# Loaded row blocks: one 1 MB transfer for two pairs in place of two of 512 KB

### Which function is being tuned?

```python
def L0(e_in, adj, ...):                       # e_in (5120, 64), adj (5120, 5120)
    e = par * (diag[:, None] * e_in @ W) + e_in       # W, par by users and items
    h = adj @ (adj.T @ e)
    return layernorm_affine(h) + e_in

def L1(X, t, Wt, B, W1, b1, W2, b2):          # Wt is adj
    h = tanh(concat([X, t]) @ W1 + b1)
    XB = X @ B.T
    return h @ W2 + b2 + Wt @ XB - sum(Wt, axis=1) * XB

x = layernorm(x + L0(x, adj, ...))
x = layernorm(x + L1(x, t, adj, ...))
```

### What was edited?

The two pairs of a loaded chunk come as one transfer, 8 KB to a partition, into the space of two neighbouring buffers; it waits until both pairs there are used. The host lays the two pairs side by side. The order of issue within a panel changes from row, piece, row, piece, row, piece, row, piece, piece to rows, piece, piece, rows, piece, piece, piece. TensorE waits for the landing of the transfer that holds its pair.

```diff
-        def rows_landings(k, u, m):
-
-            n = u * LOADS + m
-            return k * (SLOTS * LOADS // BUFFERS * 16) + (16 * (n // BUFFERS) + 16)
+        def rows_landings(k, u):
+
+            return k * (SLOTS * 16) + (16 * u + 16)
...
-            def load_rows(k, u, m):
+            def load_rows(k, u, at):
 
-                pair = loaded_count(k, u, m)
+                pair = loaded_count(k, u, 2 * at)
                 if not isinstance(pair, int) or pair >= BUFFERS:
-                    sp.wait_ge(rows_used, pair + (1 - BUFFERS))
-                sp.dma_start(loaded_pair(u * LOADS + m), adj_rows[bass.ds(pair * P, P), :]
-                             ).then_inc(rows_landed[(u * LOADS + m) % BUFFERS], 16)
+                    sp.wait_ge(rows_used, pair + (2 - BUFFERS))
+                sp.dma_start(scratch[:, 2 * at * PAIR:2 * (at + 1) * PAIR],
+                             adj_rows[bass.ds((k * (SLOTS * 2) + (u * 2 + at)) * P, P), :]
+                             ).then_inc(rows_landed[at], 16)
...
-                    for m in range(LOADS):
-                        load_rows(k, u, m)
-                        for c in ahead[m:m + 1] if m < LOADS - 1 else ahead[m:]:
+                    for at in range(LOADS // 2):
+                        load_rows(k, u, at)
+                        for c in ahead[2:] if at else ahead[:2]:
                             load_piece(k + (u + 1) // SLOTS, (u + 1) % SLOTS, c)
 
-            for c in PIECE_ORDER[:MADES]:
-                load_piece(0, 0, c)
-                load_rows(0, 0, PIECE_ORDER.index(c))
-            for m in range(MADES, LOADS):
-                load_rows(0, 0, m)
+            load_piece(0, 0, PIECE_ORDER[0])
+            load_rows(0, 0, 0)
+            load_piece(0, 0, PIECE_ORDER[1])
+            load_rows(0, 0, 1)
+            load_piece(0, 0, PIECE_ORDER[2])
...
-                    pe.wait_ge(rows_landed[(u * LOADS + m) % BUFFERS], rows_landings(k, u, m))
+                    pe.wait_ge(rows_landed[m // 2], rows_landings(k, u))
...
-        "adj_rows": by_pair[:, [c * 2 + t // 2 for c, t in LOADED]].reshape(-1, PAIR),
+        "adj_rows": by_pair[:, [c * 2 + t // 2 for c, t in LOADED]].reshape(PANELS, LOADS // 2, 2, P, PAIR)
+        .transpose(0, 1, 3, 2, 4).reshape(-1, 2 * PAIR),
```

More of the change, by code:

```diff
@@ L269, in gnn_kernel @@
         early_landed = [sem(f"early_landed_{c}") for c in range(EARLY)]
-        rows_landed = [sem(f"rows_landed_{m}") for m in range(BUFFERS)]
+        rows_landed = [sem(f"rows_landed_{at}") for at in range(BUFFERS // 2)]
         rows_used = sem("rows_used")
```

### Where does the old version spend its time?

How to read it: one execution, slowest core, us unless ns; L and a number is a source line. 1 busy time by engine, 2 the same in 40 slices (tenths; PEclk the granted TensorE clock), 3 DMA queues, 4 the chain that set the end, 5 groups by cost and what they waited for, 6 DMA issues and landing times.

```text
span 604.4 us, 10068 instructions
## 1 busy us (share of the span) xinstructions
PE 563.6 (93%) x3400; PEld 250.2 (41%) x3400; DVE 377.3 (62%) x688; ACT 279.0 (46%) x519; POOL 290.0 (48%) x474
## 2 busy tenths in 40 slices
PE   5359999999999999999999999899999999999993
PEld 5234444444444444444444444233433233333331
DVE  3999888888998888889888883557650000000045
ACT  2566886666678766666886663211121300000011
POOL 0566887777778777777876673700016000000023
PEclk9689999999999999999999999899999999999998
DMA  7999999999999999999999985269999999999992
GB/s 303 423 419 416 417 418 417 416 416 418 417 418 419 419 417 417 420 417 420 418 418 416 417 346 186 109 272 423 420 421 421 422 421 419 422 421 422 421 422 112
DMA packets 39053, 235.38 MB, mean 389 GB/s; under 512 B 4336, under 2 KB 4720, under 8 KB 15728
## 3 DMA queue, kind: packets, MB, share of 16 engines
q1 hardware_dynamic: 39024, 235.02, 94.7%
HBM read 233.69 MB, written 1.31 MB: 389 GB/s over the span
## 4 chain that ended last, share of the span: by engine, by line
DMA 47%; PE 45%; DVE 3%; issue 2%; POOL 1%; ACT 1%; SPq 0%; DVEq 0%; POOLq 0%
DMA scratch<-in_adj_rows 36%; PE acc L860 20%; DMA ring<-in_adj 9%; PE acc L812 9%; PE bank_a L780 6%; PE bank_v L780 6%; PE bank_y L759 1%; POOL scratch L437 1%; DMA ring<-in_x 1%; PE bank_v L901 1%; PE acc L909 1%; PE acc L752 1%; DVE e_ht L615 1%; PE bank_v L752 1%; DVE e_ht L610 1%
## 5 line engine op out<-in xcount | busy, mean ns | idle before, releaser
L437 POOL COPY scratch<-scratch 32x512 f32<-32x512 f32 x360 | 234.3, 651 | 101.8 <-DVE scratch L630 48.2
L502 ACT COPY scratch<-scratch 32x512 f32<-32x512 f32 x360 | 221.8, 616 | 20.4 <-DVE scratch L630 9.3
L812 PE MATMUL acc<-ring,y_sb 128*64 128x512 f32 x800 | 200.0, 597 | 1.2 <-DVE y_sb L661 1.2
L860 PE MATMUL acc<-ring,scratch 128*64 128x512 f32 x776 | 171.7, 597 | 2.0 <-DMA ring<-in_adj 1.4
L639 DVE COPY scratch<-scratch 32x512 f32<-32x512 f32 x240 | 145.9, 608 | 3.4
L630 DVE STREAM_TRANSPOSE scratch<-ring 128x2048 f32<-128x2048 f32 x60 | 138.6, 2311 | 5.9 <-DVE scratch L639 0.8
L780 PE MATMUL bank_v<-scratch,e_ht 128*64 128x256 f32 x800 | 101.7, 387 | 11.5 <-DVE scratch L639 7.6
L780 PE MATMUL bank_a<-scratch,e_ht 128*64 128x256 f32 x800 | 102.7, 387 | 6.2 <-DMA scratch<-in_adj_rows 5.6
L860 PEld LDWEIGHTS acc<-ring,scratch 128*64 128x64 f32 x776 | 54.4, 138 | 113.1 <-issue 104.9
L780 PEld LDWEIGHTS bank_v<-scratch,e_ht 128*64 128x64 f32 x800 | 57.1, 139 | 75.5 <-issue 34.8
L780 PEld LDWEIGHTS bank_a<-scratch,e_ht 128*64 128x64 f32 x800 | 57.3, 139 | 72.9 <-issue 38.6
(11 more groups left out here) (67 smaller groups left out, 202.6 us busy)
## 6 DMA issues: line engine op xcount, KB each, us to landing
ring<-in_adj SPq DMA_DIRECT2D x177, 1024.0 KB, 17.6
scratch<-in_adj_rows SPq DMA_DIRECT2D x80, 512.0 KB, 15.6
scratch<-in_adj SPq DMA_DIRECT2D x3, 1024.0 KB, 4.8
ring<-in_x SPq DMA_DIRECT2D x1, 1280.0 KB, 5.7
out_rows<-scratch SPq DMA_DIRECT2D x5, 256.0 KB, 2.0
scratch<-in_x SPq DMA_DIRECT2D x1, 1024.0 KB, 4.8
scratch<-in_x SPq DMA_DIRECT2D x1, 256.0 KB, 2.6
columns_sb<-in_columns SPq DMA_DIRECT2D x1, 181.5 KB, 5.6
```

Of the source, the lines that this page charges most:

```text
L437: last = nc.gpsimd.tensor_copy(quadrant_column(made_unit(n), r, q), quadrant_column(blocks_of(n), q, r))
L502: last = nc.scalar.copy(quadrant_column(made_unit(n), r, q), quadrant_column(blocks_of(n), q, r))
L812: last = pe.matmul(acc[h * D:(h + 1) * D, c, :], y_sb[:, f * D:(f + 1) * D], piece(u, c, f, h), start=first and f == 0, stop=False, skip_g ...
L860: last = pe.matmul(acc[h * D:(h + 1) * D, c, :], weights[:, f * D:(f + 1) * D], early_piece(c, f, h) if early else piece(u, c, f, h), star ...
```

### How long did it take before?

| what | value |
|---|---|
| time, median of 3 | 604.66 us (603.42 to 605.24) |
| profiled execution, its own time | 606.29 us |
| its span | 604.4 us, mean granted clock 0.977 |
| PE busy | 563.6 us (93%) |
| DVE / ACT / POOL busy | 377.3 / 279.0 / 290.0 us |
| moved by DMA | 235.38 MB, mean 389 GB/s over the span |
| ring pieces, issue to landing | 177 of 1024 KB, median 17.6 us |
| loaded pairs, issue to landing | 80 of 512 KB, median 15.6 us |

### Did it help?

Change in run time: -0.45%.

| | before | after |
|---|---|---|
| time, median of 12 | 604.79 us (602.85 to 606.84) | 601.90 us (601.12 to 602.93) |
| ratio, 95% interval | | 0.9955 (0.9942 to 0.9968) |
| profiled execution, its own time | 606.29 us | 601.38 us |
| its span | 604.4 us | 599.6 us |
| DMA packets | 39053 | 33293 |

The kernel became 2.9 us faster by the medians. The two profiled spans differ by 4.8 us. The clock doesn't make the 2.9 us: in the mean of the timed runs it was 0.979 both for the kernel before (23 runs) and for the kernel after (12 runs).

A forecast was written before the change was run, and what follows sets the result against it. The prediction took the DMA queue to bound the pass where the change acts, at 17.54 us a panel against TensorE's 17.21 us. It summed 604.7 - 2.4 + 0.6 = 602.9 us, range 600.9 to 605.3 us.

The forecast's parts named there:

- a gain of 2.4 us: First pass: 8 KB packets at 421 GB/s save 0.12 to 0.14 us a panel over 18 panels, about 2.4 us.
- a cost of 0.6 us: Panel start: the first megabyte is needed whole, so TensorE runs about 0.6 us later against the queue.
- 17.43 us a panel: First pass: 7.34 MB a panel at 421 GB/s takes 17.43 us, still above TensorE's 17.21 us.
- The later reload: Reload issued at 205.2, 12.9 us before the next panel; over 10 us of older transfers keep the queue from running dry.
- The strongest way to the other side: Packets bring nothing; 0.6 us once and some 0.1 us a panel give 607 us; slower by over 0.3%: chance 0.12.

### Why was the prediction right?

It gave 602.9 us, from 600.9 to 605.3; 601.90 was measured, against 604.79 us before. The cause came as forecast. The two terms, a gain of 2.4 us and a cost of 0.6 us, were right in kind, and the gain was larger than its term.

**The cause of the gain.** The row blocks that are loaded beside the ring pieces were cut into 4 KB packets, and the DMA queue, which never ran dry in the first pass, was slower than TensorE. The prediction said that 8 KB packets would bring the first pass from 418 to the 421 GB/s of the second pass, where all packets are 8 KB. That is shown. The rate became 420 to 422 GB/s. With 4 KB packets, and the host layout that goes with them, put back into the changed kernel, and nothing else, it fell to 417 and 418 GB/s and the time rose from 601.90 to 605.41 us. With 2 KB packets it was 411 GB/s and 611.27 us.

On a DMA engine the recorded packets show the price. These are means over the whole execution; the changed kernel with 4 KB packets put back has 162.8 ns, much like the kernel before:

| kernel | packet | mean ns | for 8 KB |
|---|---|---|---|
| before | 4096 B | 161.8 | 323.7 |
| after | 8192 B | 314.8 | 314.8 |
| changed, with 2 KB packets | 2048 B | 87.7 | 350.9 |

An additional packet costs 9 to 12 ns. Each of 16 engines has 16 fewer in a panel: 16 x 9 ns = 0.14 us, which is the difference measured between panels: they were 17.54 us apart before, and are 17.40 us apart after. The Trainium skill, page "DMA: Bandwidth & Descriptors", section "Why small descriptors are slow (HBM only)", names a fixed overhead of about 3 cycles for each packet. The trace agrees that there is a fixed cost. The 9 ns are more than twice 3 cycles of the 850 MHz fabric that the page states (3.5 ns, an estimate from the page), and still visible at 4 KB.

**The size of the gain was under-estimated.** The term of the prediction was 2.4 us: 0.12 to 0.14 us a panel, over the 18 panels that pass until TensorE begins the last but one. Between the changed kernel with 4 KB and with 8 KB packets 3.5 us were measured (605.41 and 601.90 us), and each of these times comes from runs that spread over 2 to 3 us. The steps of the term hold: 17.43 us a panel was forecast and 17.40 us measured, and the rows of 18 to 19 panels had been loaded when TensorE last waited for the queue. This gives 2.5 to 2.7 us. The traces show where more lies. At the last panel but one the queue was 3.3 us ahead of the kernel before, and 0.6 us of that came in a single panel near the end, which took 18.39 us where its neighbours took 17.54, and 17.69 us after, where they took 17.40. The prediction took every panel as equal. Why that panel is long, and so whether a repeat would show the same 0.6 us, is open.

The term also counted on a queue that bounds the whole pass. In fact TensorE waited little from about 60 us until about 148 us before and 165 us after: its panels were 17.21 us apart, its own pace, and used up what had landed ahead of it. Only then did the queue set the distance. This took nothing from the gain, because the queue was busy all the time and kept what it had saved.

**The cost.** The first megabyte has to land whole before a panel can start, so TensorE stands further behind the queue, by 0.6 us once. That it comes once is shown; its size is known only roughly. The new order and waits, with 4 KB packets, measured 605.41 us in one transfer and 605.66 us in two, beside 604.67 us before, so 0.7 and 1.0 us; the clock was a little lower in these runs too (0.978 and 0.977 in the mean, against 0.979). The 95% interval of the first ratio to before holds 1 (0.9993 to 1.0026), and that of the second (1.0001 to 1.0033) leaves it out only just. In the traces the panel that starts at 218.07 before starts at 218.38 and 218.49, 0.3 and 0.4 us later. The sum -3.5 + 0.7 = -2.8 is near the measured -2.9, but proves nothing more, as it takes the 605.41 us in and out again.

**The later reload starves nobody.** The changed kernel loads a buffer again only when both pairs in it are used. The prediction said that more than 10 us of older transfers still stand in the queue then, some 13 us ahead of the next use. After the change the rows take 12.7 us in the median from issue to landing, of which one megabyte's own time is 2.5 us, and the DMA share is 1.01 in every window from 20 to 340 us: the queue did not run dry.

**The strongest way to the other side** was that the packets bring nothing and the coarser order costs each panel a wait. The first half fell; of the second only the single shift is left, no cost that repeats in each panel: with 4 KB packets the new order had the 17.54 us from panel to panel of before.

### What carries over to other kernels?

Where the DMA queue and no engine bounds a stage, compare its GB/s with a stage of the same kernel whose packets are longer: the difference is what longer packets can give, until an engine is reached (TensorE alone needed 17.21 us a panel here, so at most 0.19 us a panel is left). Joining transfers paid through the length of the run in one partition; their number made no difference that could be told from the spread (605.41 us with one, 605.66 us with two). It cost a later start, since more has to land before the work can begin. Do not split a transfer by partitions to keep its runs long: by halves, the same bytes made this kernel a third slower.

### What did the runs show of the hardware that was not expected?

- Two transfers of 64 partitions in place of one of 128, both in 8 KB packets, took the kernel from 601.90 to 810.84 us. Two sevenths of the bytes of the pass were in such transfers, yet the pass fell from 421 to between 261 and 279 GB/s, with DMA engines 97 to 101% busy; the recorded 8 KB packets of the whole kernel took 422 ns in the mean, not 315, while in its pass 2 the rate was the usual 421 GB/s.
- A packet's fixed cost of 9 to 12 ns can be measured at 4 KB: it makes a panel 17.54 us long in place of 17.40, 0.8%, in a pass in which two sevenths of the bytes come in such packets.
- Between the passes, where TensorE waits for VectorE for 2.7 us, its granted clock falls, by an amount that differs between executions. Here are the windows of the kernel before:

```profile
385.00:390.00 5.00, 2.26 (x9) 0.48 (x5) 4.35 (x20) 1.05 (x3) 4.46 (x4) 0.84 0.00 0
390.00:395.00 5.00, 5.00 (x15) 1.53 (x14) 0.84 (x6) 1.05 (x3) 0.00 (x0) 0.50 0.00 0
395.00:400.00 5.00, 5.00 (x26) 1.76 (x24) 4.23 (x18) 0.30 (x1) 0.00 (x0) 0.98 0.47 170
```

and of the kernel after, 2.8 us earlier in the same work, where the lower level of 1.2 GHz (0.50) fills no window:

```profile
385.00:390.00 5.00, 4.31 (x13) 1.61 (x15) 2.25 (x15) 1.31 (x4) 1.75 (x2) 0.70 0.00 0
390.00:395.00 5.00, 5.00 (x24) 1.59 (x22) 3.94 (x19) 0.79 (x3) 0.00 (x0) 0.96 0.38 116
```

From the second product of the last panel to the first of pass 2, the kernel before took 15.6 us (377.91 to 393.49) and the kernel after 14.5 us (375.12 to 389.66). A group of four products there took 1.97 us before and 1.08 us after. This is the 1 us by which single spans mislead. The kernel with two transfers of 4 KB packets, in the order of after, also fell to 0.50, so it does not go with the change by what these traces show. The timed runs spread with the clock too: of the kernel before, the three at a mean clock of 0.976 took 606.20 to 606.54 us, and the seven at 0.981 or 0.982 took 602.59 to 604.67 us. A few runs would not have shown a change of 0.5%.
